# Opening of the first attention: tokens and their statistics ahead of the constants, the fills of the keys' stacks divided between GpSimd and VectorE

## The chip, the core and the metric

The kernel runs on one core of one Trainium2 chip. The metric is the device time of one launch in microseconds. PE is TensorE, DVE is VectorE, ACT is ScalarE, POOL is GpSimd and SP is SyncE, whose queue issues most DMAs.

## The reference, cut to what matters

There are 16 batches of 512 tokens with 128 features. Two layers follow one another, each an attention and a mixture of experts, with modulation from a small matrix product. Only the first attention bears on the change:

```python
h = _layernorm(x, axis=-1) * (1 + ca) + sa
q = h @ W_q
latent_kv = (h @ W_k + h @ W_v) @ W_down_kv
k_rec, v_rec = latent_kv @ W_up_k, latent_kv @ W_up_v      # 16 heads of 8
scores = einsum('bhqd,bhkd->bhqk', qh, k_rec) / sqrt(128)
scores = scores * exp(-0.01 * abs(t[:, None] - t[None, :]))
attn = softmax(scores)
x = x + ga * ((attn @ v_rec) @ W_o)
```

## The kernel before, in words

`program` runs six blocks in a fixed order: `modulation`, `decayed_attention`, `experts`, `window_attention`, `experts`, `combine`. Each block ends in a barrier of all engines, so that a block starts when the one before it is over. The change is in `decayed_attention`, which in the profile begins at about 29.4 us and ends at about 1190 us.

In this block each engine has its program written out by hand, in order, and engines wait for one another by semaphores. A batch p goes through these steps:

- SP loads its tokens (`xin`) and its modulation (`mcol`), in `load_x`; both count on `x_in`.
- DVE takes the statistics (`statistics`, L883 to L893, the last one the tensor_scalar on `mv`), POOL makes `rstd` (`deviation`, L1145), DVE makes `nmr` (`shift`, L897), and ACT normalises to `xn` (L724).
- PE transposes `xn` (L548). Projections to q, kv, the latent and k follow (L554 to L569), each with an ACT copy between; the values come last (L575).
- DVE multiplies q and k by two rows of decay each (`decay`, L905 and L906), to `full`. POOL splits the float32 values into three bf16 parts (`split_parts`, L1154 to L1163), in four instructions for q and four for k.
- SP stores the parts to memory (`store_parts`, six DMAs) and loads them back as stacks (`load_stack`): `stack_q` and `stack_k` hold for each pair of heads 48 rows of products in each half of the 128 partitions.

`stack_k` has 51 rows in use in each half. The last three multiply the negated maxima that SP stores into `stack_q` (`store_maxima`, L448), and must hold ones. So rows 32 to 63 and rows 96 to 127 of both buffers of `stack_k` are filled with ones once, at the start, before the first load writes over a part of them. A fill is 32 partitions by 8192 bf16 elements (L872). There are two buffers (batches 0 and 1, later reused) and two halves, so four fills, all on DVE. They stand first in DVE's program with the other memsets of the block: the ones and zeros of `vx`, then `half`, `pot`, `lang`, `both`, `ones16` and `zero`. Everything that counts on `cleared` (9 in all) is waited for by PE, SP and POOL before their first work; PE and ACT wait for all constants (`const_in`, 160) and, with DVE, for six routing constants (`route_in`).

Behind the opening, PE computes scores of batch 0 for the maxima (L583), eight groups of four ahead of the main loop, and DVE takes them (L915). After four groups DVE splits the maxima of a unit, PE transposes them, ACT copies them (`cT`, L758) and SP stores them; then the main loop of 256 groups starts with scores (L606), the diagonal from POOL (`sdc`, L1172), exponentials on ACT (L771) and the weighing (L621). SP's order in the opening is: ten constants, tokens of batches 0 and 1, six routing constants, `store_parts` of batch 0, four `load_stack` of batch 0, tokens of batch 2, `store_parts` of batch 1, `store_maxima(0)`, and only then `load_stack` of batch 1. POOL's order is, for each of batches 0 and 1, `deviation`, the split of q, the split of k; then the diagonals.

Of the kernel before, what the change touches and what calls it, by code (L numbers as in the profile page):

```python
# [10 lines left out]
ACT = mybir.ActivationFunctionType  # L11
AX = mybir.AxisListType

P = 128
NB, S, D = 16, 512, 128
NH, HD = 16, 8
NC = S // P
# [151 lines left out]
HALF = 64  # L169
# [9 lines left out]
def decayed_attention(nc, x, xo, cols, gates, w_q, w_k, w_v, w_o, w_down, w_up_k, w_up_v, k_rows, k_late, k_ident,  # L179
# [3 lines left out]
    with ExitStack() as ctx:  # L183
        sb = lambda n, s, d=F32: ctx.enter_context(nc.sbuf_tensor(n, s, d))
        ps = lambda n, s: ctx.enter_context(nc.psum_tensor(n, s, F32))
        sem = semaphores_of(nc, ctx, "da_")
# [11 lines left out]
        xin = [sb(f"xin{i}", [P, NC, D]) for i in range(2)]  # L198
# [77 lines left out]
        const_in = sem("const_in")  # L276
        turned = sem("turned")
        cleared = sem("cleared")
        x_in = [sem(f"x_in{i}") for i in range(2)]
        res_in = [sem(f"res_in{i}") for i in range(2)]  # L280
        parts_out = [sem(f"parts_out{n}") for n in "qk"]
# [115 lines left out]
        with nc.Block() as block:  # L397
            @block.sync
            def _(sp):
                for dst, src in ((ident[:], k_ident), (late[:], k_late), (wq[:], w_q), (wk[:], w_k), (wv[:], w_v),  # L400
                                 (wo[:], w_o), (wdown[:], w_down), (wup[:, 0, :], w_up_k), (wup[:, 1, :], w_up_v)):
                    sp.dma_start(dst, src).then_inc(const_in, 16)
                sp.dma_start(rows[:], k_rows[None, :, :].to_broadcast([P, 4, S])).then_inc(const_in, 16)

                def load_x(p):
                    if p >= 2:
                        sp.wait_ge(xn_ready, p - 1)
                    sp.dma_start(xin[p % 2][:], x[p].rearrange("(c p) d -> p c d", p=P)).then_inc(x_in[p % 2], 16)
                    if p >= 2:
                        sp.wait_ge(sco_free, sco_use["h", p - 2] + 1)  # L410
                    sp.dma_start(mcol[p % 2][:], cols[p]).then_inc(x_in[p % 2], 16)
# [15 lines left out]
                def load_stack(p, side, which):  # L427
                    if p >= 2:
                        sp.wait_ge(sco_full, sco_use["exp", STEPS * (p - 1) - 1, 3] + 1)
                    sp.wait_ge(parts_out[which], 16 * 6 * (p + 1))  # L430
                    stack = (stack_q, stack_k)[which]
                    for a in range(2):
                        sp.dma_start(stack[p % 2][HALF * a:HALF * a + KMAX, side],
                                     bounce[which][p % 2][side, :, HALF * a:HALF * a + HALF, :])\
                            .then_inc(stack_in[side][p % 2], 16)
# [26 lines left out]
                    sp.wait_ge(xout_ready, b + 1)  # L462
                    sp.dma_start(xo[b].rearrange("(c p) d -> p c d", p=P), xout[:]).then_inc(out_done, 16)

                load_x(0)
                load_x(1)
                for dst, src in ((triu[:], k_prefix), (wr[:], w_router), (iota[:], k_iota[0:1, :].to_broadcast([P, NE])),
                                 (base[:], k_base.unsqueeze(0).to_broadcast([P, NE])),
                                 (rbias[:, 0:NE], router_b.unsqueeze(0).to_broadcast([P, NE])),
                                 (rbias[:, NE:], lang_b.unsqueeze(0).to_broadcast([P, 4]))):  # L470
                    sp.dma_start(dst, src).then_inc(route_in, 16)
                sp.wait_ge(cleared, 9)
                store_parts(0, 0)
                store_parts(0, 1)
                for side in range(2):
# [55 lines left out]
            def _(pe):  # L531
# [143 lines left out]
                        "V": project_v, "c": transpose_maxima, "O": turn_heads, "T2": turn_tokens, "WO": project_out}  # L675

                pe.wait_ge(const_in, 160)
                pe.wait_ge(cleared, 9)
                pe.wait_ge(turned, 4)
                pe.wait_ge(route_in, 16 * 6)  # L680
                pe.wait_ge(blank, 1)
                for name, p in first_uses():
                    does[name](p)
                pe.wait_ge(stack_in[0][0], 16 * 4)
                for g in range(LEAD):
                    for j in range(4):
# [27 lines left out]
            def _(act):  # L714
# [32 lines left out]
                def keep_values(p):  # L747
                    src = full_sco(("V", p))
                    if p >= 2:
                        act.wait_ge(pv_done, STEPS * (p - 1))  # L750
                    nc.scalar.activation(vx[p % 2][:, :, :, 0:HD], src[:].rearrange("p (c h d) -> p c h d", c=NC, h=NH),
                                         ACT.Copy).then_inc(sco_free, 1)

                def keep_maxima(unit):
                    src = full_sco(("c", unit))
                    if unit >= 2:
                        act.wait_ge(c_in[unit % 2], 64 * (unit // 2))
                    nc.scalar.activation(cT[unit % 2][:], src[0:12, :].bitcast(BF16)[:, 0:S], ACT.Copy)\  # L758
                        .then_inc(sco_free, 1)
# [50 lines left out]

                act.wait_ge(const_in, 160)
                nc.scalar.activation(identb[:], ident[:], ACT.Copy).then_inc(turned, 1)
                act.wait_ge(route_in, 16 * 6)
                nc.scalar.activation(triu16[:], triu[:], ACT.Copy).then_inc(turned, 1)
                for turned_w, w in ((wq_turned, wq[:]), (wup_turned, wup[:, 0, :])):
                    for a in range(2):
                        last = nc.scalar.activation(
# [7 lines left out]
                for p in range(2):  # L825
                    normalise(p)
                    modulate(p)
                    keep_kv(p)
                    keep_lat(p)
                    if p == 0:  # L830
                        keep_values(0)
                keep_maxima(0)
                for g in range(NG):
                    b, f = g // STEPS, g % STEPS
# [28 lines left out]
            def _(dve):  # L863
                def full_max(key):
                    dve.wait_ge(max_full, max_use[key] + 1)
                    return max_bank(key)

                for par in range(2):
                    nc.vector.memset(vx[par][:, :, :, HD:HD + 1], 1.0).then_inc(cleared, 1)
                    nc.vector.memset(vx[par][:, :, :, HD + 1:], 0.0).then_inc(cleared, 1)  # L870
                    for a in range(2):
                        nc.vector.memset(stack_k[par][HALF * a + 32:HALF * a + HALF], 1.0).then_inc(cleared, 1)  # L872
                nc.vector.memset(half[:], -0.5)
                nc.vector.memset(pot[:], 0.0).then_inc(cleared, 1)
                nc.vector.memset(lang[:, :, 4:5], 0.0)
                nc.vector.memset(both[:, NC], 0.0)
                nc.vector.memset(ones16[:], 1.0)
                nc.vector.memset(zero[:], 0.0).then_inc(blank, 1)
                dve.wait_ge(const_in, 160)

                def statistics(p):
                    dve.wait_ge(x_in[p % 2], 32 * (p // 2) + 32)
# [16 lines left out]

                def decay(p, which):  # L900
                    src = full_max(("qk"[which], p))
                    n = 2 * p + which
                    if n >= 1:
                        dve.wait_ge(cut, 4 * n - 2)
                    nc.vector.tensor_tensor(full[:, 0, :], src[:], rows[:, 2 * which, :], ALU.mult)  # L905
                    nc.vector.tensor_tensor(full[:, 1, :], src[:], rows[:, 2 * which + 1, :], ALU.mult)\  # L906
                        .then_inc(max_free, 1)
# [170 lines left out]
                            (4, 2): 9, (6, 0): 10, (6, 1): 11, (6, 2): 12, (7, 0): 13, (7, 2): 14, (9, 0): 15, (9, 1): 16,  # L1078
                            (9, 2): 17, (9, 3): 18, (10, 0): 19, (10, 1): 20}

                dve.wait_ge(route_in, 16 * 6)
                nc.vector.tensor_copy(first[:], base[:]).then_inc(based, 1)
                for p in range(2):
                    statistics(p)
                    shift(p)
                    decay(p, 0)
                    decay(p, 1)
                for g in range(LEAD):
                    for j in range(4):
                        maxima(g, j)  # L1090
                        if g == 4:
                            split_maxima(0, j)
# [47 lines left out]
            def _(pool):  # L1140
# [61 lines left out]
                            out=xs[:, :], out_offset=bass.IndirectOffsetOnAxis(ap=pos2[b % 2][:, c, k:k + 1], axis=0),  # L1202
                            in_=h2[b % 2][:, c, :], in_offset=None).then_inc(scattered[b % 2], 16)

                pool.wait_ge(cleared, 9)
                for p in range(2):
                    deviation(p)
                    for which in range(2):
# [1337 lines left out]
```

## Time and profile before

| what | value |
|---|---|
| median of 3 runs | 2493.32 us (2487.5 to 2499.59) |
| profiled execution | 2493.87 us |
| its span | 2492.1 us |
| busy share of the span | PE 78%, DVE 61%, ACT 48%, POOL 44% |
| span of `decayed_attention` | about 29.4 to 1190 us |
| granted TensorE clock | 0.50 from 29 to 66 us, 0.94 from 333 to 1190 us |

The profile is one execution, with times in microseconds from the start of its span. "Idle before, releaser" tells how long an engine did nothing before an instruction, and what ended that; a wait for several things is put down to the one that came last. "Issue" stands for a time in which nothing that the profile shows was waited for.

### The profile page before, as it was taken

Reading aid. Unit: us, or ns where it says so; the run is one execution under the profiler, and the core shown is the slowest. Engines: PE = TensorE matmul, PEld = TensorE weight load, DVE = VectorE, ACT = ScalarE, POOL = GpSimd, SP = SyncE. Lnnn points to the kernel's source line nnn. Section 1 sums busy time; section 2 is a strip of 40 time slices with the busy share of each in tenths; the row PEclk is TensorE's granted clock in tenths of the full one; section 3 lists DMA queues with packets and bytes.
Section 4 is the critical chain, followed back from the end, with each engine's and each line's share of the span. In section 5 each row is a group of like instructions: output and inputs, shape, how many; then the busy total and the mean of one; then the engine's idle time right before and its main releaser. Section 6 shows DMA issues by size and latency. Waiting matters only on the chain. (4 is left out here: it accounts for less than half of the span.)

```text
span 2492.1 us, 56043 instructions
## 1 busy us (share of the span) xinstructions
PE 1943.5 (78%) x20256; PEld 1185.6 (48%) x20256; DVE 1514.9 (61%) x5251; ACT 1185.8 (48%) x2431; POOL 1099.0 (44%) x1044
## 2 busy tenths in 40 slices
PE   1498888988898888888846999728989996399920
PEld 0133333333333333333325999615777775399920
DVE  4477778788878788777822212235787776344422
ACT  0156666566666666566733444315655552133300
POOL 0544466556556655555440111144577644110136
PEclk6589999899999999899977999857998897699965
DMA  2334233333333333333116776322122211466435
GB/s 55 130 114 135 88 113 126 104 102 126 104 96 113 123 105 109 98 119 96 29 42 213 230 232 228 118 44 68 51 74 61 71 38 37 170 209 211 153 91 140
DMA packets 225517, 284.52 MB, mean 114 GB/s; under 512 B 53692, under 2 KB 194396, under 8 KB 218972
## 3 DMA queue, kind: packets, MB, share of 16 engines
q1 hardware_dynamic: 199132, 236.86, 30.7%
q0 software_dynamic: 17664, 39.88, 5.1%
q10 hardware_dynamic: 8448, 4.20, 0.6%
q8 instruction: 164, 2.69, 0.4%
q14 instruction: 109, 0.89, 0.1%
HBM read 183.98 MB, written 94.77 MB: 112 GB/s over the span
## 5 line engine op out<-in xcount | busy, mean ns | idle before, releaser
L915 DVE CUSTOM_DVE_ANT_0 sd<-pmax,late 128x512 f32<-128x512 f32 x1024 | 674.8, 682 | 159.5 <-PE pmax L583 158.6
L771 ACT ACTIVATE pt<-psco 128x512 f32<-128x512 f32 x1024 | 556.1, 596 | 262.4 <-PE psco L611 257.7
L1172 POOL TENSOR_TENSOR sdc<-sd,cmax 128x512 f32<-128x512 f32 x256 | 266.6, 1041 | 416.6 <-DVE cmax L915 381.1
L621 PE MATMUL pot<-pt,vx 128*16 128x512 f32 x2048 | 292.4, 645 | 11.9 <-ACT oTs L777 11.9
L583 PE MATMUL pmax<-stack_k,stack_q 48*128 48x512 bf16 x1024 | 246.6, 408 | 35.5 <-DVE full L906 15.5
L1445 POOL DMA_DIRECT2D ys<-e_ysb x112 | 60.7, 542 | 484.3 <-DVE e_ysb L1427 484.3
L606 PE MATMUL psco<-stack_q,stack_k 51*128 51x128 bf16 (+2 forms) x1536 | 183.7, 280 | 91.0 <-ACT pt L771 80.5
L1325 PE MATMUL e_phid<-e_xT,e_wall 128*128 128x256 f32 x896 | 235.5, 384 | 5.9 <-DMA e_wall<-pack 4.5
L611 PE MATMUL psco<-ident,sdc 128*128 128x128 f32 x1024 | 233.0, 311 | 0.0
L1340 PEld LDWEIGHTS e_py<-e_wall,e_act_out 128*128 128x128 f32 x1792 | 217.4, 192 | 5.7
L1340 PE MATMUL e_py<-e_wall,e_act_out 128*128 128x128 f32 x1792 | 217.8, 275 | 0.0
L1427 DVE TENSOR_TENSOR e_ysb<-e_py,e_wall 128x256 f32<-128x256 f32 x112 | 47.6, 425 | 245.7 <-PE e_py L1340 245.7
L1370 ACT ACTIVATE e_act_out<-e_phid,e_wall 128x256 f32<-128x256 f32 x288 | 123.2, 474 | 142.3 <-PE e_phid L1325 142.3
L1325 PEld LDWEIGHTS e_phid<-e_xT,e_wall 128*128 128x128 f32 x896 | 163.6, 193 | 25.2 <-DMA e_wall<-pack 5.3
L611 PEld LDWEIGHTS psco<-ident,sdc 128*128 128x128 f32 x1024 | 106.2, 145 | 113.7 <-issue 98.9
L606 PEld LDWEIGHTS psco<-stack_q,stack_k 51*128 51x128 bf16 x1536 | 76.3, 96 | 174.8 <-ACT pt L771 143.5
L583 PEld LDWEIGHTS pmax<-stack_k,stack_q 48*128 48x128 bf16 x1024 | 57.6, 93 | 208.4 <-issue 98.5
L2457 POOL DMA_INDIRECT wa_y<-ys,wa_pos x128 | 126.3, 987 | 66.3 <-issue 36.5
L1365 ACT ACTIVATE e_sig<-e_phid,e_wall 128x256 f32<-128x256 f32 x160 | 75.8, 474 | 140.4 <-PE e_phid L1329 140.4
L1201 POOL DMA_INDIRECT xs<-ro_h,ro_pos x128 | 125.6, 981 | 33.9 <-issue 31.2
L1418 DVE SCALAR_TENSOR_TENSOR e_act_out<-e_phid,e_wall,e_sig 128x256 f32<-128x256 f32 x160 | 77.1, 483 | 85.7 <-ACT e_sig L1365 85.7
L2228 DVE TENSOR_REDUCE wa_mx<-wa_psc 128x8 f32<-128x512 f32 x128 | 85.4, 680 | 57.8 <-PE wa_psc L1878 55.2
(284 smaller groups left out, 3331.6 us busy)
## 6 DMA issues: line engine op xcount, KB each, us to landing
e_wall<-pack SPq DMA_DIRECT2D x72, 578.0 KB, 4.2
e_wall<-pack SPq DMA_DIRECT2D x40, 836.0 KB, 4.8
stack_q<-bounceq SPq DMA_DIRECT2D x64, 384.0 KB
stack_k<-bouncek SPq DMA_DIRECT2D x64, 384.0 KB
e_xt<-xs SPq DMA_DIRECT2D x112, 128.0 KB, 2.2
ys<-e_ysb POOLq DMA_DIRECT2D x112, 128.0 KB, 2.3
bounceq<-partsq SPq DMA_DIRECT2D x32, 384.0 KB, 3.2
bouncek<-partsk SPq DMA_DIRECT2D x32, 384.0 KB, 3.2
```

The source lines that it names most:

```text
L583: nc.tensor.matmul(out[:], stack_q[b % 2][o:o + KMAX, 0, i, c * P:(c + 1) * P], stack_k[b % 2][o:o + KMAX, 0, i, :], start=True, stop=True ...
L606: nc.tensor.matmul(out[a][:, past], stack_k[b % 2][o:o + KEXP, side, 2 * u + i, keys], stack_q[b % 2][o:o + KEXP, side, 2 * u + i, past], ...
L611: nc.tensor.transpose(out[a][:, keys], sdc[:, g % NSD, place(2 * i + a), :], ident[:])\
L621: last = nc.tensor.matmul(pot[32 * j:32 * j + 16, :], vx[b % 2][:, c, 4 * u + j, :], pt[g % 2][:, j, :], start=(c == 0), stop=(c == NC - 1 ...
L771: nc.scalar.activation(pt[g % 2][:, j, :], src[:], ACT.Exp).then_inc(sco_free, 1)
L915: nc.vector.tensor_tensor_reduce(out=sd[g % 2][:, place(j), :], in0=src[:], in1=late[:, o:o + S], scale=1.0, scalar=LOWEST, op0=ALU.mult, ...
L1172: nc.gpsimd.tensor_tensor(sdc[:, g % NSD], sd[g % 2][:, :, c * P:(c + 1) * P], cmax[:, u % 2, c, :].unsqueeze(2).to_broadcast([P, 4, P]), ...
L1201: nc.gpsimd.indirect_dma_start(out=xs[:, :], out_offset=bass.IndirectOffsetOnAxis(ap=pos2[b % 2][:, c, k:k + 1], axis=0), in_=h2[b % 2][:, ...
L1325: last = nc.tensor.matmul(phid[j][:, 0, :], w[:, j * P:(j + 1) * P], xT[t % 2][:], start=True, stop=True, skip_group_check=True)
L1340: last = nc.tensor.matmul(py[t % 2][:, c * D:(c + 1) * D], act_out[t % 2][:, j, c * P:(c + 1) * P], w2[:, j, :], start=(j == 0 and c == 0) ...
L1370: nc.scalar.activation(act_out[t % 2][:, j, :], phid[j][:, 0, :], ACT.Gelu, bias=b1[:, j:j + 1]).then_inc(act_ready, 1)
L2457: nc.gpsimd.indirect_dma_start(out=y[p % 2][:, c, k, :], out_offset=None, in_=ys[:, :], in_offset=bass.IndirectOffsetOnAxis(ap=pos[:, p, 2 ...
```

## The change

The tokens of batch 0 and their modulation become SP's first two DMAs. DVE starts with the memset of `half`, the statistics and the shift of batch 0; the small memsets follow in a function `clear()`. The fills of `stack_k[0]` go to POOL, ahead of its first `deviation`, and those of `stack_k[1]` are DVE's behind the decays of batch 1. They count on new semaphores `ones[0]` and `ones[1]`, which SP waits for before it loads a stack and PE before its first score. PE's waits for `cleared` (now 5), `blank`, `route_in` and the fourth `turned` move behind the projections; ACT's `triu16` and DVE's copy to `first`, with their waits for `route_in`, move behind both batches.

```diff
@@ decayed_attention
+        ones = [sem(f"ones{i}") for i in range(2)]
@@ sync
+                sp.dma_start(xin[0][:], x[0].rearrange("(c p) d -> p c d", p=P)).then_inc(x_in[0], 16)
+                sp.dma_start(mcol[0][:], cols[0]).then_inc(x_in[0], 16)
                 for dst, src in ((ident[:], k_ident), (late[:], k_late), (wq[:], w_q), (wk[:], w_k), (wv[:], w_v),
...
@@ sync, load_stack
                     sp.wait_ge(parts_out[which], 16 * 6 * (p + 1))
+                    if p < 2:
+                        sp.wait_ge(ones[p], 2)
@@ sync
-                load_x(0)
                 load_x(1)
...
-                sp.wait_ge(cleared, 9)
                 store_parts(0, 0)
@@ tensor
                 pe.wait_ge(const_in, 160)
-                pe.wait_ge(cleared, 9)
-                pe.wait_ge(turned, 4)
-                pe.wait_ge(route_in, 16 * 6)
-                pe.wait_ge(blank, 1)
+                pe.wait_ge(turned, 3)
                 for name, p in first_uses():
                     does[name](p)
+                pe.wait_ge(cleared, 5)
+                pe.wait_ge(blank, 1)
+                pe.wait_ge(route_in, 16 * 6)
+                pe.wait_ge(turned, 4)
+                for par in range(2):
+                    pe.wait_ge(ones[par], 2)
                 pe.wait_ge(stack_in[0][0], 16 * 4)
@@ scalar
                 nc.scalar.activation(identb[:], ident[:], ACT.Copy).then_inc(turned, 1)
-                act.wait_ge(route_in, 16 * 6)
-                nc.scalar.activation(triu16[:], triu[:], ACT.Copy).then_inc(turned, 1)
...
+                act.wait_ge(route_in, 16 * 6)
+                nc.scalar.activation(triu16[:], triu[:], ACT.Copy).then_inc(turned, 1)
                 keep_maxima(0)
@@ vector
-                for par in range(2):
-                    nc.vector.memset(vx[par][:, :, :, HD:HD + 1], 1.0).then_inc(cleared, 1)
-                    nc.vector.memset(vx[par][:, :, :, HD + 1:], 0.0).then_inc(cleared, 1)
-                    for a in range(2):
-                        nc.vector.memset(stack_k[par][HALF * a + 32:HALF * a + HALF], 1.0).then_inc(cleared, 1)
                 nc.vector.memset(half[:], -0.5)
...
-                dve.wait_ge(const_in, 160)
+                def clear():
+                    for par in range(2):
+                        nc.vector.memset(vx[par][:, :, :, HD:HD + 1], 1.0).then_inc(cleared, 1)
+                        nc.vector.memset(vx[par][:, :, :, HD + 1:], 0.0).then_inc(cleared, 1)
+                    nc.vector.memset(pot[:], 0.0).then_inc(cleared, 1)
...
+                def fill_ones(a):
+
+                    nc.vector.memset(stack_k[1][HALF * a + 32:HALF * a + HALF], 1.0).then_inc(ones[1], 1)
@@ vector, decay
+                    if p == 0:
+                        dve.wait_ge(const_in, 160)
@@ vector
-                dve.wait_ge(route_in, 16 * 6)
-                nc.vector.tensor_copy(first[:], base[:]).then_inc(based, 1)
                 for p in range(2):
                     statistics(p)
                     shift(p)
+                    if p == 0:
+                        clear()
                     decay(p, 0)
                     decay(p, 1)
+                    if p == 1:
+                        fill_ones(0)
+                        fill_ones(1)
+                dve.wait_ge(route_in, 16 * 6)
+                nc.vector.tensor_copy(first[:], base[:]).then_inc(based, 1)
@@ gpsimd
-                pool.wait_ge(cleared, 9)
+                for a in range(2):
+                    nc.gpsimd.memset(stack_k[0][HALF * a + 32:HALF * a + HALF], 1.0).then_inc(ones[0], 1)
+                pool.wait_ge(ones[0], 2)
                 for p in range(2):
                     deviation(p)
```

## Rows read from the trace of the kernel before

**Rows 1.** The page: span, then each engine's busy us, share and instructions.
```profile
span 2492.1 us, 56043 instructions
...
PE 1943.5 (78%) x20256; PEld 1185.6 (48%) x20256; DVE 1514.9 (61%) x5251; ACT 1185.8 (48%) x2431; POOL 1099.0 (44%) x1044
```

**Rows 2.** Stages: length, PE, PEld, DVE, ACT, POOL busy, PEclk, DMA share, GB/s.
```profile
29.00:66.00 37.00, 0.00 (x0) 0.00 (x0) 29.05 (x10) 1.41 (x6) 0.00 (x0) 0.50 0.22 68
...
113.00:133.00 20.00, 18.79 (x38) 3.41 (x38) 19.43 (x65) 0.59 (x1) 7.28 (x7) 0.50 0.61 218
...
333.00:1190.00 857.00, 754.72 (x5147) 295.72 (x5149) 683.62 (x2588) 542.02 (x1059) 495.26 (x431) 0.94 0.35 108
```

**Rows 3.** Timeline, 29 to 66 us: start, duration, engine, line, operation, count, idle before.
```profile
29.45 0.35 SPq L402 DMA_DIRECT2D ident<-k_ident  x1
29.58 0.11 DVE L869 MEMSET vx<- 128x64 f32 x1 [11.36 <-PEq L70]
...
34.10 0.43 SPq L408 DMA_DIRECT2D xin<-L_attn_x  x1
...
38.23 0.31 ACT L812 ACTIVATE identb<-ident 128x128 bf16<-128x128 f32 x1 [32.13 <-DMA rows<-k_rows]
...
41.97 0.49 ACT L817 ACTIVATE wq_turned<-wq 128x64 f32<-128x64 f32 x2
...
49.87 6.88 DVE L872 MEMSET stack_k<- 32x8192 bf16 x1 [1.76 <-issue]
58.52 6.88 DVE L872 MEMSET stack_k<- 32x8192 bf16 x1 [1.76 <-issue]
```

**Rows 4.** Timeline, 66 to 93 us: batch 0's chain, and the start of batch 1's.
```profile
66.52 0.86 DVE L886 BATCH_NORM_STATS2 stat<-xin 128x6 f32<-128x128 f32 x4
...
67.83 0.17 DVE L893 TENSOR_SCALAR mv<-mv 128x4 f32<-128x4 f32 x1
68.15 1.04 POOL L1145 TENSOR_TENSOR rstd<-mv,half 128x4 f32<-128x4 f32 x1 [67.72 <-DVE mv L893]
...
69.42 1.64 ACT L724 ACTIVATE xn<-xin,nmr,rstd 128x128 f32<-128x128 f32 x4 [26.57 <-DVE nmr L897]
...
75.28 0.69 DVE L905 TENSOR_TENSOR full<-pmax,rows 128x512 f32<-128x512 f32 x1 [5.89 <-PE pmax L554]
...
84.86 2.10 DVE L893 TENSOR_SCALAR mv<-mv 128x4 f32<-128x4 f32 x1
...
90.48 1.01 POOL L1145 TENSOR_TENSOR rstd<-mv,half 128x4 f32<-128x4 f32 x1 [0.24 <-POOL partsk L1163]
```

**Rows 5.** Waits, 29 to 113 us: total us, times, longest.
```profile
ACT xn L724 <- DVE nmr L897: 33.6, 2, 26.6
...
PE psco L548 <- ACT xn L724: 66.7, 2, 57.3
```

**Rows 6.** Timeline, 100 to 133 us: last decay, first score, batch 1's stores, `cT`.
```profile
104.14 0.68 DVE L906 TENSOR_TENSOR full<-pmax,rows 128x512 f32<-128x512 f32 x1
...
112.93 1.03 PE L583 MATMUL pmax<-stack_k,stack_q 48*128 48x512 bf16 x4 [9.44 <-DMA stack_k<-bouncek]
...
122.93 4.05 SPq L423 DMA_DIRECT2D bouncek<-partsk  x6
...
127.79 0.59 ACT L758 ACTIVATE cT<-psco 12x512 bf16<-12x512 bf16 x1 [25.48 <-PE psco L590]
```

**Rows 7.** Groups of POOL's instructions by line and shape: busy us, mean ns, idle before.
```profile
L1157 POOL TENSOR_TENSOR rest<-full,partsq 128x1024 f32<-128x1024 f32 x16 | 34.0, 2127 | 0.2
...
L1154 POOL CAST partsq<-full 128x1024 bf16<-128x1024 f32 x16 | 16.6, 1037 | 47.6 <-DVE full L906 47.6
...
L2525 POOL MEMSET const-bfloat16-1.0<- 128x1 bf16 x1 | 0.1, 102 | 0.0
```

**Rows 8.** DMA issues (count, KB, median us to landing), and SP's waits, 29 to 150 us.
```profile
xin<-L_attn_x SPq DMA_DIRECT2D x4, 256.0 KB, 4.2
...
SPq L414 <- POOLq L1165: 44.2, 1, 44.2
```

More of the change, by code:

```diff
@@ L866, in full_max @@
                     return max_bank(key)
-                for par in range(2):
-                    nc.vector.memset(vx[par][:, :, :, HD:HD + 1], 1.0).then_inc(cleared, 1)
-                    nc.vector.memset(vx[par][:, :, :, HD + 1:], 0.0).then_inc(cleared, 1)
-                    for a in range(2):
-                        nc.vector.memset(stack_k[par][HALF * a + 32:HALF * a + HALF], 1.0).then_inc(cleared, 1)
-                nc.vector.memset(half[:], -0.5)
[L874 to L878, printed above, removed]
-                dve.wait_ge(const_in, 160)
+                nc.vector.memset(half[:], -0.5)
+                def clear():
[3 more added lines that the diff above has]
+                    nc.vector.memset(pot[:], 0.0).then_inc(cleared, 1)
+                    nc.vector.memset(lang[:, :, 4:5], 0.0)
+                    nc.vector.memset(both[:, NC], 0.0)
+                    nc.vector.memset(ones16[:], 1.0)
+                    nc.vector.memset(zero[:], 0.0).then_inc(blank, 1)
+                def fill_ones(a):
+                    nc.vector.memset(stack_k[1][HALF * a + 32:HALF * a + HALF], 1.0).then_inc(ones[1], 1)
                 def statistics(p):
```

## The prediction, made before the changed kernel ran

> **What bounds the kernel now.** I read the page first, then the stages, then the timeline of the opening. The page gives a span of 2492.1 us with no engine at its limit over all of it [rows 1]. The table of stages places the change: from 29 to 66 us PE does nothing, while DVE is busy 29.05 of 37 us [rows 2]. The reader is to see in the timeline what DVE does there: four fills of the keys' stacks. One is recorded as 6.88 us with 1.76 us of unexplained idle time in front, and the fourth ends at 65.40, so a fill really costs 8.65 us (58.52 less 49.87, with the same idle time in it) [rows 3]. The tokens of the first batch are asked for at 34.10 and the constants have landed at 38.23, when ACT starts [rows 3]; the statistics start only at 66.52 [rows 4]. So the fills, and no load, hold the opening. The table of waits says it again: ACT waits 26.6 us for `nmr` and PE 57.3 us for `xn` [rows 5].
>
> After that the opening is one chain through all engines: `rstd` at 68.15, `xn` at 69.42, batch 0's projections, POOL's splitting of q and k, right behind which `rstd` of batch 1 starts at 90.48, its projections, and the last decay on DVE, which ends at 104.82 [rows 4, 6]. PE then idles until the first score for the maxima at 112.93; 9.4 us of that wait are put down to the stack's load [rows 6]. From 113 to 133 us DVE is busy 19.43 of 20 us, and from 333 to 1190 us PE 754.72 of 857: both are paced by work and not by an event that comes at a fixed time [rows 2]. So whatever moves 112.93 moves the end by as much, as the blocks behind it follow one after the other.
>
> **The change part by part.** Two times set the sum: X, by which `rstd` of batch 0 (68.15 before) comes sooner, and L, by which the first score for the maxima comes later than 112.93 less X.
>
> 1. *Four fills leave DVE's head.* What remains ahead of the statistics is the 0.06 us memset of `half`. The small memsets (two pairs for vx, pot, zero and others, about 2.2 us) go behind `nmr`, where DVE idles 5.89 us before the first decay [rows 4]: cost 0, with 3.7 us of cover left.
>
> 2. *Tokens first.* Two DMAs move ahead of ten on SP's queue. The ten are issued from 29.45 to 34.10, 0.47 us each [rows 3], so the constants go back by 0.94 us. They are due at 38.23 before, so at about 39.2. ACT then has `identb` (0.31 us) and two turned weights (0.49 us for each, as for `wq` [rows 3]) ahead of `xn`, to about 40.5: `triu16` is moved behind both batches, and ACT's wait for the routing constants with it. So `xn` can't start before about 40.5, against 69.42 [rows 4]: X is at most 28.9. The x that is asked for at 29.45 lands in 4.2 us (median for that line [rows 8]), and statistics take 1.4 us, to about 35: hidden under POOL's fills.
>
> 3. *POOL fills batch 0's stacks, and `deviation(0)` stands behind both fills in POOL's order.* This is the new head of the chain, and its price is not in the trace: the only memsets of POOL have one element per partition and take 0.10 us [rows 7]. Bounds by the nearest rows: the cast of 1024 elements takes 1.037 us (one read and one write per element, 1.01 ns each), the two-input operation of 1024 takes 2.127 us, 2.08 ns an element [rows 7]. A fill has 8192 elements per partition: 8.3 us by the cast, 17.0 by the two-input operation. A fill reads nothing, so I take the cast, and take off 0.10 of fixed cost as in the small memset: 0.915 ns x 8192 + 0.1 = 7.6 us. Two are 15.2 us. POOL has nothing ahead of them in this block, so they start when DVE's first memset did, at 29.6 [rows 3]: over at 44.8, and with 0.2 us of semaphore `rstd` starts at 45.0. X = 68.15 - 45.0 = 23.15. The ends of this term: 34.0 us for both (X = 4.35), and, below, both together no dearer than one (X = 28.9, the limit of part 2). A DVE tensor_scalar that meets POOL's work can be held: L893 took 2.10 us at 84.86 beside POOL's operation and 0.17 at 67.83 [rows 4]. Here it would be held by POOL's fill, to its end at worst, which `deviation(0)` waits for anyway: 0 to 0.2 us.
>
> The Trainium skill (GPSIMD Engine Reference, section 3.1) has simple loops of GpSimd bound by a port at 1.03 cycles per element of a 1.2 GHz clock. That would make a fill 7.0 us as an estimate, both 14.1, and the time 1.1 us shorter than mine; no row here shows a fill.
>
> 4. *DVE fills batch 1's stacks behind the last decay.* In the old order DVE idles there, from 104.82 until PE's first score at 112.93 gives it work [rows 6]. Two fills are 17.3 us [rows 3], so they end at 122.1 less X. PE has a new wait for both ahead of the first score, though that score reads batch 0's stack alone; DVE, too, has its maxima queued behind the fills. The load of the stack, the wait before, would be done at 112.93 less X. So L = 122.2 - 112.9 = 9.3 us: more than a third of X is given back. If POOL's split of batch 1, which runs beside the fills, held DVE by the shared path as in L893, a fill would be delayed by at most one POOL operation, 2.1 us. If the fills held POOL, the parts of batch 1 would come late, by up to 17 us; they are needed on SP's queue ahead of the maxima's store, which waits for the first unit's `cT` to 128.38 before (127.79 and 0.59 [rows 6]), 15.5 us after PE's start. The fills, the split and the six stores (4.05 us [rows 6]) would be done before that; what is left is a late first diagonal, about 3 us. I take 0 for both and keep 0 to 3.
>
> The Trainium skill (SBUF — State Buffer, section "Who interferes with whom") says that a VectorE instruction with at most one SBUF input and outside the two-port modes doesn't contend with GpSimd. By that rule both of these are 0; the held L893 is of the other kind, in accord with it, and no row has a large memset beside POOL's work.
>
> 5. *Waits and queues.* PE's waits for cleared, blank, routing constants and `turned` 4 move behind the projections; all are met long before. `triu16` (0.31 us) lands on ACT before `keep_maxima(0)`, where ACT idles 25.48 us [rows 6]: 0. DVE's copy to `first` moves into the time before the maxima: 0.1 us at most. SP's dropped wait for `cleared` costs nothing, as its next wait is for the parts (44.2 us [rows 8]). SP's new wait for `ones[0]` is met before POOL's first split; that for `ones[1]` stands at the load of batch 1's stack, behind the maxima's store, after the fills: 0. All DMA work of the opening stands 9.3 us earlier against PE than it did, so nothing is late there.
>
> Sum: 23.15 - 9.3 = 13.85 us, against the profiled execution's own 2493.87 us (span 2492.1): 2480.0. The median of the three runs, 2493.32, is 0.55 us below that execution, which makes no difference in this.
>
> **Rivals.**
>
> A. *POOL's two fills overlap.* They go to partitions 32 to 63 and 96 to 127, with no common partition. All large POOL rows are of 128 partitions, so no row speaks for or against. If both cost what one costs (7.6 us, over at 37.3), the constants become the bound, X = 28.9 and the time is 2493.9 - (28.9 - 9.3) = 2474.3. The Trainium skill (GPSIMD Engine Reference, section 2.1) says that each of GpSimd's cores serves 16 partitions and starts on the next instruction when its own share is done; by that rule this is what happens.
>
> B. *POOL's fill is dear: slower.* At 2.08 ns an element `rstd` starts at 63.8, X = 4.35 and the time is 2493.9 + 5.0 = 2498.9. It decides from both fills over 29.05 us (68.15 - 29.8 - 9.3), 1.77 ns an element. For it: no POOL operation in the trace has this shape, and the two-input one is at this price. Against it: a fill reads nothing, and the cast, with one read, is under 1.77 ns [rows 7].
>
> C. *The change does nothing that can be told.* DVE's fills, stretched beside POOL (part 4), take 3 us more and the POOL fills 8.3 each: 2493.9 - 21.75 + 12.3 = 2484.5. For it: L893. Against it: POOL's 16 casts have a mean of 1.037 us, as in this stretch, whatever DVE does beside them [rows 7].
>
> **The numbers.** Forecast 0.44 (2480.0, alone 2477 to 2484), A 0.36, B 0.09, C 0.11. About 0.5%, 12.5 us, is what can be told from no change: the line is at 2480.8. The forecast lies on it; I give 0.27 of its 0.44 to faster and 0.17 to same. Faster: 0.27 + 0.36 = 0.63. Same: 0.17 + 0.10 = 0.27. Slower: 0.10. The three runs of before lie within 6.3 us of their median; the range is 2470 to 2488, which leaves out B and the tails.
>
> **What would show it.** Two POOL memsets at 29.6; `rstd` at 45 (37 to 39: A; after 59: B). No fill of DVE before the first `xn`; two behind the last decay, 8.65 us apart. PE's first score 122.2 - X, so 99.05, with a wait that ends with DVE's fill and not with a DMA. The score's lead of X - 9.3 should stay unchanged to 1190 and to the end. I am wrong if a fill on POOL is outside 7 to 8.5 us, if the two overlap, if PE starts by the DMA, or if the lead at 113 is not the one at the end.

## The result: 0.55% faster, by the route that was forecast

Fifteen runs of the changed kernel have a median of 2484.98 us (2470.51 to 2491.81), fifteen of the kernel before 2494.89 us (2487.5 to 2517.01). The ratio is 0.9945 with a 95% interval of 0.9922 to 0.9968, or 13.7 us (8 to 19) of 2494. The two medians are 9.9 us apart and the two means 14.3, both within that interval. A second set of twelve runs gave 0.9940 (0.9909 to 0.9972). The forecast was 2480.0, a ratio of 0.9944 to the profiled execution's 2493.87.

The profiled execution took 2474.20 us. Its page begins:

```profile
span 2472.4 us, 56051 instructions
...
PE 1947.1 (79%) x20256; PEld 1189.8 (48%) x20256; DVE 1504.1 (61%) x5249; ACT 1184.8 (48%) x2431; POOL 1113.1 (45%) x1046
```

The line holds busy time, share of the span and number of instructions of each engine. Against [rows 1] POOL has 14 us more and DVE 11 us less; no other engine has changed by more than 4.2 us. The timeline of its opening, with columns as in [rows 3], answers to [rows 3, 4, 6]:

```profile
30.29 0.39 SPq L401 DMA_DIRECT2D xin<-L_attn_x  x1
30.29 13.89 POOL L1222 MEMSET stack_k<- 32x8192 bf16 x2 [29.85 <-POOLq L70]
...
33.30 0.88 DVE L895 BATCH_NORM_STATS2 stat<-xin 128x6 f32<-128x128 f32 x4 [2.87 <-DMA mcol<-cols]
...
34.62 2.61 DVE L902 TENSOR_SCALAR mv<-mv 128x4 f32<-128x4 f32 x1
...
40.73 0.31 ACT L818 ACTIVATE identb<-ident 128x128 bf16<-128x128 f32 x1 [34.36 <-DMA rows<-k_rows]
...
44.27 1.04 POOL L1161 TENSOR_TENSOR rstd<-mv,half 128x4 f32<-128x4 f32 x1
...
45.55 1.65 ACT L730 ACTIVATE xn<-xin,nmr,rstd 128x128 f32<-128x128 f32 x4 [3.72 <-DVE nmr L906]
...
66.60 1.01 POOL L1161 TENSOR_TENSOR rstd<-mv,half 128x4 f32<-128x4 f32 x1 [0.24 <-POOL partsk L1179]
...
80.07 0.68 DVE L917 TENSOR_TENSOR full<-pmax,rows 128x512 f32<-128x512 f32 x1
...
82.51 6.88 DVE L888 MEMSET stack_k<- 32x8192 bf16 x1 [1.76 <-issue]
...
91.16 6.88 DVE L888 MEMSET stack_k<- 32x8192 bf16 x1 [1.76 <-issue]
...
98.40 1.04 PE L586 MATMUL pmax<-stack_k,stack_q 48*128 48x512 bf16 x4 [18.98 <-DVE stack_k L888]
```

The reader is to see three things. POOL's two fills end at 44.18 and `rstd` follows them directly. The constants landed before that (ACT had them at 40.73) and so had the tokens (33.30). And the first score, whose wait ended with a DMA before [rows 6], now waits 18.98 us and is let go by DVE's second fill of a stack that it does not read.

The first score comes at 98.40 in place of 112.93, a lead of 14.5 us. But the attention block itself began 0.84 us later in this execution (30.29, against 29.45 in [rows 3]). All times of the table below are therefore taken from the block's first DMA, so that the modulation ahead of it, which put that DMA between 28.5 and 30.7 us in these executions, is left out. "Main loop" is the stretch from the first to the last score of L606 (its line in the kernel before), "clock" PE's mean granted share in it. In the kernel before it runs from 133.1 to 1265.5 us of the span, so the attention block does not end at about 1190 us, as the description of the kernel had it, but behind 1265.5.

| kernel | rstd | xn | first decay | first score | main loop | clock | profiled run |
|---|---|---|---|---|---|---|---|
| before | 38.7 | 40.0 | 45.8 | 83.5 | 1132.4 | 0.94 | 2493.87 |
| before, again | 38.7 | 40.0 | 45.8 | 82.1 | 1138.8 | 0.93 | 2496.80 |
| changed | 14.0 | 15.3 | 21.1 | 68.1 | 1128.7 | 0.95 | 2474.20 |
| changed, again | 14.0 | 15.3 | 21.1 | 69.0 | 1138.9 | 0.94 | 2492.39 |
| tokens late | 14.1 | 15.4 | 21.2 | 69.1 | 1138.6 | 0.94 | 2491.37 |
| all fills on POOL | 27.9 | 29.2 | 35.1 | 71.9 | 1147.4 | 0.93 | 2499.48 |
| all fills on DVE | 4.5 | 11.4 | 25.3 | 72.2 | 1130.0 | 0.95 | 2483.58 |
| one fill in the gap | 14.0 | 15.8 | 21.7 | 60.8 | 1145.3 | 0.93 | 2488.55 |
| whole fills | 7.1 | 10.7 | 16.6 | 54.4 | 1129.7 | 0.95 | 2464.78 |
| halved fills | 4.5 | 11.5 | 17.4 | 52.2 | 1122.6 | 0.95 | 2461.21 |
| best | 4.6 | 5.9 | 11.8 | 46.7 | 1150.5 | 0.92 | 2474.90 |
| best, again | 4.7 | 5.9 | 11.9 | 46.7 | 1114.4 | 0.96 | 2438.82 |

The last column is one execution each and must not be read as the worth of an edit: it moves above all with the main loop's clock, as shown below. The opening's columns repeat within 0.1 us up to the first decay, but the first score differed by 1.4 us between the two profiles of the kernel before and by 0.9 between those of the changed kernel. So the changed kernel's lead at the first score is 13.1 to 15.4 us.

### The profile page after: what moved, and what is told of

The parts are those of the page before. It is cut to its first block and busy times, and to the rows that moved or that the text cites. A ratio compares the mean times of both kernels' runs of the same rounds, so it can differ in the third digit from the quotient of the medians.

```text
span 2472.4 us, 56051 instructions
## 1 busy us (share of the span) xinstructions
PE 1947.1 (79%) x20256; PEld 1189.8 (48%) x20256; DVE 1504.1 (61%) x5249; ACT 1184.8 (48%) x2431; POOL 1113.1 (45%) x1046
## 3 DMA queue, kind: packets, MB, share of 16 engines
q8 instruction: 164, 2.69, 0.5%
## 5 line engine op out<-in xcount | busy, mean ns | idle before, releaser
L624 PE MATMUL pot<-pt,vx 128*16 128x512 f32 x2048 | 291.8, 643 | 11.8 <-ACT oTs L783 11.8
```

The costliest lines, as they stand in the source:

```text
L624: last = nc.tensor.matmul(pot[32 * j:32 * j + 16, :], vx[b % 2][:, c, 4 * u + j, :], pt[g % 2][:, j, :], start=(c == 0), stop=(c == NC - 1 ...
```

## The experiments

**Is it the early tokens?** The two DMAs go back behind the constants.

```diff
@@ sync
-                sp.dma_start(xin[0][:], ...
-                sp.dma_start(mcol[0][:], cols[0]) ...
...
+                load_x(0)
                 load_x(1)
```

> One part undone: the tokens of batch 0 and their modulation are issued behind the ten constants again, all else as in the changed kernel. Theory (POOL's two fills, one behind the other, are the head of the chain to 44.2 us): x lands near 39, the statistics end near 41, still under the fills, so rstd starts at 44.3 and the first score for the maxima at 98.4, both within 0.5 us of the changed kernel's. Rival (the early tokens bring the gain): rstd and the first score come later by the 4.7 us of ten DMA issues, rstd near 49 and the first score near 103.

`rstd` came at 14.1 us, and the first score at 69.1 against 68.1 and 69.0 in the two profiles of the changed kernel. Lines of this kernel's timeline show why:

```profile
28.85 13.89 POOL L1221 MEMSET stack_k<- 32x8192 bf16 x2 [28.40 <-POOLq L70]
...
38.75 0.87 DVE L894 BATCH_NORM_STATS2 stat<-xin 128x6 f32<-128x128 f32 x4 [9.77 <-DMA mcol<-cols]
...
40.07 2.69 DVE L901 TENSOR_SCALAR mv<-mv 128x4 f32<-128x4 f32 x1
...
42.92 1.04 POOL L1160 TENSOR_TENSOR rstd<-mv,half 128x4 f32<-128x4 f32 x1 [0.18 <-DVE mv L901]
...
97.94 1.04 PE L585 MATMUL pmax<-stack_k,stack_q 48*128 48x512 bf16 x4 [18.98 <-DVE stack_k L887]
```

The statistics start 9.9 us behind the block's first DMA and not 3.0, and still end when POOL's fills do. The part of the change that its name puts first is worth nothing as long as POOL's head is 13.9 us long. The rival falls.

**Does the tail cost what the sum said?** First, all four fills go to POOL's head, and none stands behind the last decay.

```diff
@@ gpsimd
-                for a in range(2):
-                    nc.gpsimd.memset(stack_k[0][...], 1.0).then_inc(ones[0], 1)
-                pool.wait_ge(ones[0], 2)
+                for buf in range(2):
+                    for a in range(2):
+                        nc.gpsimd.memset(stack_k[buf][...], 1.0).then_inc(ones[buf], 1)
+                pool.wait_ge(ones[1], 2)
@@ vector
-                        fill_ones(0)
-                        fill_ones(1)
```

> POOL does all four fills in front of its first deviation, DVE none. Theory: POOL's head is 4 x 6.92 = 27.7 us, so rstd starts at 58.1 (13.85 later than in the changed kernel), and with no fill behind the last decay PE's first score waits for the stack's load again, 44.8 us behind rstd as in the kernel before: 102.9, only 4.5 us later than the changed kernel's 98.4. Rival 1 (the fills behind the last decay cost nothing, the stack's load is the real bound in both): the first score moves by the full 13.85, to 112.3. Rival 2 (POOL's fills on different partitions overlap in part): rstd before 58.

`rstd` moved by 13.9 us, the first score by only 2.9 to 3.8 (71.9 against 69.0 and 68.1): 10 to 11 of 13.9 us came back. PE's wait ends with the load again:

```profile
28.76 27.83 POOL L1220 MEMSET stack_k<- 32x8192 bf16 x4 [28.32 <-POOLq L70]
...
56.69 1.04 POOL L1158 TENSOR_TENSOR rstd<-mv,half 128x4 f32<-128x4 f32 x1
...
100.65 1.03 PE L586 MATMUL pmax<-stack_k,stack_q 48*128 48x512 bf16 x4 [9.22 <-DMA stack_k<-bouncek]
```

From `rstd` of batch 0 to the first score are 44.0 us here, 44.8 and 43.4 in the two profiles of the kernel before, and 54.1 and 55.0 in those of the changed kernel; the difference is L, 9.4 to 11.7 us, where the sum had 9.3. Both rivals of the expectation fall, that of overlapping fills too: four take 27.83 us, two 13.89.

Second, one of DVE's two fills moves into the gap in which DVE waits for `rstd`.

```diff
@@ vector
                     statistics(p)
+                    if p == 0:
+                        fill_ones(0)
                     shift(p)
...
                     if p == 1:
-                        fill_ones(0)
                         fill_ones(1)
```

> One of DVE's two fills of batch 1's stack is moved from behind the last decay into the gap between the statistics and nmr of batch 0, where DVE idles 8.11 us. Theory: the first score is then ruled by the stack's load, with 0.3 us left of the one fill: 89 to 91 us instead of 98.4, nmr late by about 0.6 us. DVE's last statistics instruction is held by POOL to 37.2, so the fill ends near 45.9. Rival (the stack's load sets the first score in any case, the fills only lie in front of it in the trace): the first score stays at 98 to 99. Second rival (a DVE fill beside POOL's fill is held, or holds it): DVE's fill starts only at 44.2 and nmr comes near 53, the first score near 98.

```profile
28.84 13.89 POOL L1223 MEMSET stack_k<- 32x8192 bf16 x2 [28.39 <-POOLq L70]
...
33.03 2.75 DVE L902 TENSOR_SCALAR mv<-mv 128x4 f32<-128x4 f32 x1
...
37.54 6.88 DVE L888 MEMSET stack_k<- 32x8192 bf16 x1 [1.76 <-issue]
...
82.38 6.88 DVE L888 MEMSET stack_k<- 32x8192 bf16 x1 [1.76 <-issue]
89.62 1.03 PE L586 MATMUL pmax<-stack_k,stack_q 48*128 48x512 bf16 x4 [10.33 <-DVE stack_k L888]
```

The first score is at 89.62, as expected, 60.8 us behind the block's first DMA against 68.1 and 69.0: 7.3 to 8.2 us of the tail's price are saved by moving one instruction. The wait still ends with DVE's remaining fill, though the load must be close behind. The timeline also settles how fills share: DVE's ran from 35.8 to 44.4 beside POOL's second, and both kept their length (8.64 and 6.95 us). Both rivals of the expectation fall.

**What does a fill's price go by?** One memset over all 128 partitions in place of two over 32 each; the further rows are written over by the loads. The waits for `ones` then count to 1.

```diff
@@ gpsimd
-                for a in range(2):
-                    nc.gpsimd.memset(stack_k[0][HALF * a + 32:HALF * a + HALF], 1.0).then_inc(ones[0], 1)
+                nc.gpsimd.memset(stack_k[0][:], 1.0).then_inc(ones[0], 1)
@@ vector, once in place of twice
+                    nc.vector.memset(stack_k[1][:], 1.0).then_inc(ones[1], 1)
```

> Each buffer of the keys' stacks is filled by one memset over all 128 partitions (8192 elements each) in place of two over 32 partitions each: one on POOL, one on DVE; the extra rows are overwritten by the loads. Theory (a fill's cost is its elements per partition, not its partitions): POOL's fill takes 6.92 us and ends at 37.2, DVE's 8.65. rstd starts near 37.5, the constants become the bound (ACT's weights end at 41.8), so xn starts at 41.9 in place of 45.55, and PE's first score comes at about 85.5 to 86 (0.6 us of the fill left behind the last decay). Time about 12.5 us under the changed kernel's, near 2472 by the medians, ratio to before 0.990. Rival (GpSimd pays by partitions, all eight of its cores at work share one write path): POOL's fill takes up to 4 x 6.92 = 27.7 us, rstd at 58, time near the kernel before.

```profile
28.63 6.92 POOL L1219 MEMSET stack_k<- 128x8192 bf16 x1 [28.19 <-POOLq L70]
...
39.36 1.63 ACT L730 ACTIVATE xn<-xin,nmr,rstd 128x128 f32<-128x128 f32 x4
...
75.75 6.88 DVE L887 MEMSET stack_k<- 128x8192 bf16 x1 [1.66 <-issue]
82.99 1.04 PE L586 MATMUL pmax<-stack_k,stack_q 48*128 48x512 bf16 x4 [10.23 <-DVE stack_k L887]
```

Four times the partitions at the same 6.92 us, and 8.54 on DVE with the idle time in front. The first score came at 82.99, where 85.5 to 86 had been expected: 1.7 us of that are the block's earlier start in this execution, the other 0.8 to 1.4 a miss. The wait still ends with DVE's fill. The ratio was 0.9896 (0.9841 to 0.9952), and the median of four runs 2471.83 us.

Then the same fills written as float32, 4096 elements, each with the bits of two bf16 ones (0x3F803F80).

> One fill per buffer over 128 partitions, and each written as float32 (4096 elements whose bits are two bf16 ones). Theory (cost goes by elements): POOL 3.5 us, DVE 4.3 to 4.4 us. Both are then hidden: xn waits for the constants as with the whole fill (10.7 us behind the block's first DMA), and the stack's load sets the first score: 53.6 in place of 54.4, with PE's wait ended by a DMA. Rival (cost goes by bytes): 6.9 and 8.65 us, all as with the whole fill.

```profile
29.37 3.51 POOL L1220 MEMSET stack_k<- 128x4096 f32 x1 [28.94 <-POOLq L71]
...
77.76 3.47 DVE L888 MEMSET stack_k<- 128x4096 f32 x1 [0.80 <-issue]
81.59 1.03 PE L587 MATMUL pmax<-stack_k,stack_q 48*128 48x512 bf16 x4 [5.96 <-DMA stack_k<-bouncek]
```

Half the elements at the same bytes take half the time on both engines (3.51 us; 4.27 with the idle time in front). PE's wait ends with the DMA and the first score is at 52.2, 1.4 us sooner than expected. What holds `xn` now are the constants, at 11.5 us (10.7 was expected), while `nmr` is ready near 6.

**Is POOL's share needed?** The order on DVE alone: statistics ahead, but all four fills on DVE, those of batch 0 behind the small memsets.

```diff
@@ vector
                         clear()
+                        fill_ones(0, 0)
+                        fill_ones(1, 0)
@@ gpsimd
-                for a in range(2):
-                    nc.gpsimd.memset(stack_k[0][...], 1.0).then_inc(ones[0], 1)
-                pool.wait_ge(ones[0], 2)
```

> Statistics ahead, but no division: all four fills on DVE, those of batch 0 behind nmr and the small memsets, those of batch 1 behind the last decay. Times from the block's first DMA. Theory: rstd at 5 us, xn at 10.7 (the constants' bound), but batch 0's first decay waits for DVE until 25.7 (16.6 without the fills), and the tail has two fills: first score at about 72, 4 us later than in the changed kernel (68.1) and 11 sooner than in the kernel before (83.5). So most of the gain would be had by the order on DVE alone. Rival (POOL's share is what brings the gain): first score near 83.

```profile
33.26 1.04 POOL L1162 TENSOR_TENSOR rstd<-mv,half 128x4 f32<-128x4 f32 x1 [32.82 <-DVE mv L901]
...
54.01 0.69 DVE L915 TENSOR_TENSOR full<-pmax,rows 128x512 f32<-128x512 f32 x1
...
100.97 1.04 PE L586 MATMUL pmax<-stack_k,stack_q 48*128 48x512 bf16 x4 [18.98 <-DVE stack_k L887]
```

All four times came within 0.8 us of what was worked out: `rstd` 4.5, `xn` 11.4, first decay 25.3, first score 72.2. Of the changed kernel's 13.1 to 15.4 us at the first score, 9.8 to 11.2 are had by the order of DVE's own program; the division with POOL adds 3 to 4.

**What is left, put together.** The best kernel has the halved fills, ACT normalises batch 0 ahead of its work on the constants, and the waits for the constants are taken apart.

```diff
@@ sync
-                for dst, src in ((ident[:], k_ident), (late[:], k_late), (wq[:], w_q), ...
+                for dst, src in ((ident[:], k_ident), (wq[:], w_q), (wk[:], w_k), (wv[:], w_v),
+                                 (wdown[:], w_down), (wup[:, 0, :], w_up_k), (wup[:, 1, :], w_up_v)):
                     sp.dma_start(dst, src).then_inc(const_in, 16)
+                (rows, then late and wo, on table_in)
@@ tensor
-                pe.wait_ge(const_in, 160)
-                pe.wait_ge(turned, 3)
+                pe.wait_ge(const_in, 112)
...
+                    if (name, p) == ("q", 0):
+                        pe.wait_ge(turned, 3)
@@ scalar
-                act.wait_ge(const_in, 160)
+                normalise(0)
+                act.wait_ge(const_in, 112)
@@ vector, gpsimd
+                    nc.vector.memset(stack_k[1][:].bitcast(F32), PAIR).then_inc(ones[1], 1)
+                nc.gpsimd.memset(stack_k[0][:].bitcast(F32), PAIR).then_inc(ones[0], 1)
```

> As the halved fills, and the constants taken apart: ident and the weights of the opening are waited for alone (seven DMAs), rows, late and wo come behind them and are waited for by the first decay and the first score; ACT normalises batch 0 ahead of its copies of the constants; PE waits for the turned weights at the first q only. Theory (each released bound shows the next): rstd at 4.6 us behind the block's first DMA, xn at 5.9, hT near 8.8 (13.6 with the whole fill), first score near 48.7 against 54.4 and, in the changed kernel, 68.1. Medians 19 us under the changed kernel's, ratio to before near 0.986. Rival (the constants' landing holds hT as much as before, because the DMA queue and not the order of the waits sets it): hT at 13.6, first score at 53.6.

```profile
35.32 1.04 POOL L1167 TENSOR_TENSOR rstd<-mv,half 128x4 f32<-128x4 f32 x1 [1.09 <-DVE mv L909]
...
36.60 1.65 ACT L736 ACTIVATE xn<-xin,nmr,rstd 128x128 f32<-128x128 f32 x4 [30.24 <-DVE nmr L913]
...
39.51 0.78 ACT L744 ACTIVATE hT<-psco,mcol 128x512 f32<-128x512 f32 x1 [0.27 <-PE psco L555]
...
77.42 1.04 PE L590 MATMUL pmax<-stack_k,stack_q 48*128 48x512 bf16 x4 [5.98 <-DMA stack_k<-bouncek]
```

`rstd` is released by the statistics and no longer by a fill; `hT` comes 8.8 us behind the block's first DMA (30.72), as expected. The first score is at 46.7, 35.3 to 36.8 sooner than before, and 2 us sooner than the 48.7 expected. In the halved and the best kernels, 20.0 to 20.1 us pass from the end of POOL's split of batch 0 (`rstd` of batch 1 starts there) to the first score; in the three other profiles without a fill in the way, those of before and of all fills on POOL, it is 21.0 to 22.5. What makes the stack's load shorter there wasn't looked into. The ratio is 0.9875 (0.9838 to 0.9913), and 0.9862 (0.9826 to 0.9898) in a second set. In the set that it shared with the changed kernel the medians are 2471.42 (six runs) and 2492.23 (twelve): 20.8 us less, where the first scores differ by 21.4 to 22.3. By the two ratios of that set, 0.9875 and 0.9940, it is 16 us, with intervals wide enough for both.

**Where the lead grew.** In the first profiles the lead went from 14.5 us at the first score (by the profiles' own time) to 19.7 at the end of the span. Three runs ask whether the change had a part in that: the changed kernel again, the kernel before again, and the best kernel again.

> The changed kernel itself, profiled and timed once more beside the other kernels. First score 68 to 69 us behind the first DMA of the attention block (68.1 in the first profile, 83.5 in the kernel before). Theory (the profiled execution's lead grew from 14.5 us at the first score to 19.7 at the end by the granted TensorE clock of the main loop, which differs between executions): the main loop's length (1128.7 us in the first profile at a mean clock of 0.942) follows the clock, and is longer when the clock is lower, as in the others (1147.4 at 0.930); the medians differ from the kernel before by 14 to 15 us, ratio 0.994. Rival (the change itself shortens the main loop): again 1129 us whatever the clock, and a ratio of 0.992.

> The kernel before, profiled once more. From the block's first DMA to the first score 83.5 us as in the first profile, within 1 us. Theory (the main loop's length goes by the clock that an execution is granted, not by the kernel): between 1122 and 1150 us, and another one than the 1132.4 us of its first profile, longer if its mean clock is under 0.94. Rival (each kernel has its own main loop): 1132 within 1 us.

> The best kernel once more. First score 46.7 us behind the block's first DMA, within 1 us. Its main loop was 1150.5 us at a mean clock of 0.92 in its first profile. Theory (that is the execution's clock): shorter than 1150 at a higher clock, and a ratio to the kernel before near 0.986. Rival (the earlier start costs the main loop its clock, and some of the 36.8 us of lead is given back there): again about 1150 at 0.92, and a ratio of 0.990 or more.

The table of stages, for the main loop of the changed kernel, first and second profile:

```profile
118.50:1247.20 1128.70, 994.69 (x6821) 388.23 (x6821) 882.72 (x3315) 722.17 (x1407) 629.01 (x547) 0.95 0.33 104
```

```profile
118.00:1256.90 1138.90, 1002.80 (x6823) 392.50 (x6822) 887.63 (x3315) 722.81 (x1407) 629.88 (x547) 0.94 0.33 103
```

and of the best kernel, first and second:

```profile
97.50:1248.00 1150.50, 1015.36 (x6821) 391.96 (x6821) 880.98 (x3315) 722.52 (x1407) 628.67 (x547) 0.92 0.33 102
```

```profile
96.51:1210.91 1114.40, 984.49 (x6821) 385.66 (x6821) 882.92 (x3315) 722.25 (x1407) 629.96 (x547) 0.96 0.33 105
```

The same program took 1150.5 and 1114.4 us for the same work; the columns are those of [rows 2]. ACT and POOL are busy for the same time in both, PE for 31 us less, at a clock of 0.96 and not 0.92. Over the twelve profiles of the table the main loop is shorter at a higher clock, with no order by kernel: 1114 us at 0.96, 1123 to 1130 at 0.95, 1132 to 1139 at 0.94, 1139 to 1147 at 0.93, 1150 at 0.92. That the earlier start costs the main loop its clock, the rival in the last expectation, falls with the best kernel's second profile, which has the highest clock of all. That the change itself shortens the main loop, the rival in the first, falls with the changed kernel's second profile: 1138.9 us, where the kernel before had 1132.4 and 1138.8. The ratio of that set, 0.9940, can't tell the 0.994 of the theory from the 0.992 of the rival.

So of the 5.2 us by which the first pair's lead grew, 3.7 lie in the main loop, and the same program differs there by more from one execution to the next; the other 1.4 lie behind it.

The second pair shows the opposite. Its lead is 12.7 us at the first score, the two main loops are equally long, and at the end of the span 4.4 us are left (2495.0 less 2490.6). The loss lies behind the main loop, in work that the change doesn't touch: it took 1233.7 us in the changed kernel's second profile and 1225.2 in its first, 1225.4 and 1226.6 in those of the kernel before. Over all twelve profiles this part spans 10 us (1225.1 to 1235.1) and the main loop 36. One of the expectations missed, too: the kernel before was to repeat its first score within 1 us, and came 1.4 us sooner.

What sets the clock of one execution stays open, as does what lengthens the part behind the main loop, where the mean clock was 0.83 in both profiles of the changed kernel. Neither was tried.

## Why the prediction was right, step by step

*What bounds (opening held by the fills and not by a load):* right. The tokens' place alone is worth nothing, and with the fills out of the way of the statistics `rstd` comes at 4.5 to 4.7 us in place of 38.7.

*Part 1, small memsets in the idle time before the first decay:* right. They end at 47.70, the decay starts at 51.40 after 3.70 us of idle time; 3.7 us of cover had been worked out.

*Part 2, the constants at 39.2 and ACT's weights to 40.5:* 40.73 and 41.83. The block had begun 0.84 us later. The tokens' two DMAs took 0.99 us to issue (30.29 to 31.28), as the sum had it; another 0.5 to 0.7 us of the constants' lateness stays unexplained. This was a bound and not a term, and was not reached. It became one in the kernels with shorter fills (`xn` at 10.7 and 11.5 us).

*Part 3, POOL's fills, 7.6 us each:* the term that was mis-sized, by 0.7 us each: 6.92. The cast was the right row to go by, and taking off a fixed cost the right direction; its 0.915 ns an element became 0.84. The estimate from the Trainium skill (GPSIMD Engine Reference, section 3.1), 1.03 cycles an element or 7.0 us a fill, agrees with the trace's 6.92, and with 3.51 for half the elements. `rstd` came at 44.27 and not 45.0: X is 23.9 by the profile's clock, 24.7 by the block's own, against 23.15. By the prediction's own words a POOL fill outside 7 to 8.5 us would have meant that it was wrong; 6.92 lies just outside. The hold of the tensor_scalar was there as L893's in [rows 4]: 34.62 and 2.61 us, let go at 37.23 when the first of POOL's fills ended, hidden as forecast.

*Part 4, L = 9.3:* right in its mechanism and a little short: 9.4 to 11.7 by the kernels without a tail. In both profiles of the changed kernel the first score stands 17.65 us behind the end of the last decay, where the sum had 17.3 for the two fills. The second profile's first score is 0.9 us later behind the same `rstd`, and that lies in batch 1's projections: from `rstd` of batch 1 to the start of the last decay 13.5 us in the first profile and 14.7 in the second. From 65 to 82 us PE was busy 7.65 us at a granted clock of 0.70 in the first and 8.89 us at 0.60 in the second, for the same projections. The other end of the range comes from the kernel before, whose stack was loaded 1.4 us sooner in its second profile. Neither engine held the other's fill, so the 0 that was taken was right. The rule of the Trainium skill (SBUF — State Buffer, "Who interferes with whom") that a VectorE instruction with at most one SBUF input, outside the two-port modes, doesn't contend with GpSimd agrees with this: DVE's memset beside POOL's (8.64 and 6.95 us), and beside POOL's casts and two-input operations (1.04 and 2.12 us, as alone), neither lengthened nor was lengthened.

*Part 5, waits and queues:* right. Nothing on SP was late: its store of batch 1's k parts, issued by 99.65, stood ahead of `cT`, and the main loop starts 20.1 to 20.2 us behind the first score in both kernels (118.5 less 98.4, 133.1 less 112.9).

*Rival A, the overlap:* wrong. The second fill starts at 37.3 when the first is over, and four take four times one. The rule of the Trainium skill (GPSIMD Engine Reference, section 2.1) on which it stood, that a core goes on to the next instruction when its own share is done, made nothing shorter here (13.89 us for two, 27.83 for four), though cores whose partitions lie outside a fill have no elements of it. The gain that this rival named was to be had otherwise: one memset over 128 partitions costs what one over 32 does.

*Rivals B and C:* a POOL fill is at 0.84 ns an element and not 2.08; C's 3 us of held fills did not occur.

*The sum:* 13.85 us forecast; 13.1 to 15.4 by the traces at the first score, 13.7 (8 to 19) by the ratio. That the two agree so closely is in part luck: X was 1.6 us larger than forecast (the shorter fills), L up to 2.4 us larger, and the two errors work against one another; and the ratio could as well have come out 5 us off. It also lies so near the line drawn at 0.5% that its interval holds both sides.

*The lead at 113 us is the lead at the end:* not shown by a pair of profiles. It went from 14.5 to 19.7 us in the first and from 12.7 to 4.4 in the second, which by the prediction's own words would make it wrong. The ratios of 15 and 12 runs, 0.9945 and 0.9940, are what bears it out: 14 to 15 us, within intervals of some 6 and 8 us to either side. The sign was badly chosen, as two executions of one kernel can differ by more than the whole lead.

## What to carry to other kernels

A wait that covers more than its reader needs turns filler work into the path: the first score came 9 to 12 us late by a wait for ones in a buffer that it doesn't read, and one fill moved into an idle gap gave 7 to 8 of them back. No run moved the wait alone; DVE, which must take the maxima, was itself busy with the fills until 98.04 us. Before work is divided between engines, make it cheap: a memset is paid by its elements per partition, so one over all partitions was worth more (14 to 15 us at the first score, against the changed kernel) than the division (3 to 4), and writing it as float32 gave another 2. And where one profile shows a lead that grows in a stage that the change didn't touch, look at the granted clock there, and profile the same kernel twice, before giving the change the credit.

## What the runs showed of the hardware

- A GpSimd memset took 6.92 us for 8192 bf16 elements per partition, over 32 and over 128 partitions alike, and 3.51 us for 4096 float32. VectorE's took 8.65 (32 partitions), 8.54 (128) and 4.27 us, with the idle time in front that the profile puts down to "issue".
- Two GpSimd memsets on partitions with nothing in common ran one behind the other: 13.89 us for two, 27.83 for four.
- A VectorE tensor_scalar over 4 elements was held until the running GpSimd memset, which reads nothing, was over: 2.61, 2.69 and 2.75 us in three kernels, in place of 0.17.
- The same program's main loop took 1114.4 us at a mean granted clock of 0.96 and 1150.5 at 0.92; PE was busy for 984 and 1015 us in it.
